# TensorE's program as a loop over pairs of groups, with operands laid at fixed places

## The diff under test

TensorE's main part becomes a hardware loop of four turns, each of two groups, on TensorE alone and without a hint to prefetch its body. Its operands must stand at fixed addresses, so GpSimd copies each group's slice of x and of the gathered weights to one of two places (`x_now`, `w2_now`). All of x is now turned before the first product, and the gather runs before it too. The second stage stands at the end of its own group, and each group's column sums are computed there. A mask's load waits for the product that last used its buffer (`acc_done`) in place of the conversion. The identity parts of W and of the weights are added by DVE and GpSimd in place of extra products. The last two samples are computed like the others; only the last mask comes in two halves, and ScalarE converts one slice of each of the last two. Lines of the diff that only remove, and blank lines, are mostly left out.

```diff
-        acc = [pb(f"acc{n}", [P, D]) for n in range(BG)]
-        mix = [pb(f"mix{n}", [P, D]) for n in range(2)]
-        gat = [pb(f"gat{n}", [P, D]) for n in range(2)]
+        ones_w = sgn[:, 0, :]
+        x_now = sb("x_now", [P, 2, T, P])
+        w2_now = sb("w2_now", [P, 2, BG * C])
+        acc = pb("acc", [P, BG, D])
+        mix = pb("mix", [P, 2, D])
+        gat = pb("gat", [P, 2, D])
...
-            def load_mask(b):
+            sp.dma_start(w_in, w_v).then_inc(w_landed, 16)
+            for n in range(2):
+                sp.dma_start(x_in[:, n, :], x_v[n, :, :]).then_inc(x_landed[n], 16)
+            for b in range(B - 1):
                 if b >= SLOTS:
-                    sp.wait_ge(signs, b - SLOTS + 1)
+                    sp.wait_ge(acc_done, b - SLOTS + 1)
                 sp.dma_start(raw[:, b % SLOTS, :], mask_v[b, :, :]).then_inc(mask_landed[b % SLOTS], 16)
-            def store(g):
+            sp.wait_ge(acc_done, B - SLOTS)
+            for n in range(2):
+                lo = 2 * D * n
+                sp.dma_start(raw[:, SLOTS - 1, lo:lo + 2 * D], mask_v[B - 1, :, lo:lo + 2 * D])\
+                    .then_inc(half_landed[n], 16)
+            for g in range(LAST):
                 sp.wait_ge(y_ready, g + 1)
                 sp.dma_start(out_v[g, :, :], y[:, g, :]).then_inc(stored, 16)
-            sp.dma_start(w_in, w_v).then_inc(w_landed, 16)
-            sp.dma_start(x_in[:, 0, :], x_v[0, :, :]).then_inc(x_landed[0], 16)
-            for b in range(B - 2):
-                load_mask(b)
-                if b == 2:
-                    sp.dma_start(x_in[:, 1, :], x_v[1, :, :]).then_inc(x_landed[1], 16)
-            for n, (j, lo, hi) in enumerate(PIECES):
-                sp.wait_ge(signs, B - SLOTS - BG + j + 1)
-                sp.dma_start(raw[:, BG + j, lo:hi], mask_v[BG * LAST + j, :, lo:hi]).then_inc(piece_landed[n], 16)
-            for g in range(LAST):
-                store(g)
-            sp.wait_ge(y_ready, LAST + 1)
+            sp.wait_ge(y_ready, G)
             sp.dma_start(out_v[LAST, 0:P - S, :], y[0:P - S, LAST, :]).then_inc(last_stored, 16)
-            sp.wait_ge(y_ready, LAST + 2)
-            sp.dma_start(out_v[LAST, P - S:P, 0:HALF], y[P - S:P, LAST, 0:HALF]).then_inc(last_stored, 16)
-            sp.wait_ge(last_stored, 48)
+            sp.wait_ge(y_ready, G + 1)
+            sp.dma_start(out_v[LAST, P - S:P, :], y[P - S:P, LAST, :]).then_inc(last_stored, 16)
+            sp.wait_ge(last_stored, 32)
             sp.wait_ge(stored, 16 * LAST)
...
+            nc.gpsimd.memset(ones_w, 0.0).then_inc(ones_w_zero, 1)
+            pool.wait_ge(ones_w_zero, 1)
+            ones_tp = ones_w.rearrange("p (t o) -> p t o", t=T)
+            nc.gpsimd.affine_select(out=ones_tp, in_=ones_tp, compare_op=ALU.not_equal, fill=1.0,
+                                    base=0, pattern=[[1, T], [-1, D]], channel_multiplier=T)\
+                .then_inc(ones_w_ready, 1)
+            pool.wait_ge(cw_landed, 16)
+            nc.gpsimd.tensor_scalar(cw[:, 0:C * C:C + 1], cw[:, 0:C * C:C + 1], 1.0, None, ALU.add)\
+                .then_inc(cw_ready, 1)
+            for g in range(G):
+                if g == 0:
+                    pool.wait_ge(xT_act, 2)
+                elif g == G // 2:
+                    pool.wait_ge(xT_act, 3)
+                    pool.wait_ge(xT_dve, 1)
+                if g >= 2:
+                    pool.wait_ge(mix_done, 2 * g - 2)
+                nc.gpsimd.tensor_copy(x_now[:, g % 2, :, :], xT[:, :, P * g:P * g + P]).then_inc(staged, BG // 2)
+                if g == 0:
+                    pool.wait_ge(w2_turned, 2)
+                if g >= 2:
+                    pool.wait_ge(y_ready, g - 1)
+                nc.gpsimd.tensor_copy(w2_now[:, g % 2, :].rearrange("p (b d) -> p b d", b=BG),
+                                      w2[:, BG * g:BG * g + BG, :]).then_inc(staged, BG // 2)
...
+            def copy_x(n, t, banks):
+                act.wait_ge(xtr_done, T * n + t + 2)
+                nc.scalar.activation(xT[:, t:t + 2, D * n:D * n + D], banks, ACT.Copy).then_inc(xT_act, 1)
+            copy_x(0, 0, mix[:, :, :])
+            copy_x(0, 2, gat[:, :, :])
+            copy_x(1, 0, acc[:, 0:2, :])
             act.wait_ge(bias_done, 1)
+            nc.scalar.activation(bias_all[:, :], gat[:, 0, :], ACT.Copy).then_inc(bias_ready, 1)
             def evacuate(b):
                 act.wait_ge(acc_done, b + 1)
+                return nc.scalar.activation(x1[:, b % SLOTS, :], acc[:, b % BG, :], ACT.Copy)
+            def convert_slice(b, t):
+                lo = D * t
+                return nc.scalar.activation(sgn[:, b % SLOTS, lo:lo + D], raw[:, b % SLOTS, lo:lo + D], ACT.Identity,
+                                            bias=minus_c[:, b:b + 1], scale=twice_c[:, b:b + 1])
+            for b in range(B - 4):
+                evacuate(b).then_inc(x1_ready, 1)
+            evacuate(B - 4)
+            act.wait_ge(mask_landed[SLOTS - 2], 16 * (B // SLOTS))
+            convert_slice(B - 2, T - 1).then_inc(x1_ready, 1)
             evacuate(B - 3)
+            act.wait_ge(half_landed[0], 16)
+            convert_slice(B - 1, 1).then_inc(x1_ready, 1)
+            evacuate(B - 2).then_inc(x1_ready, 1)
+            evacuate(B - 1).then_inc(x1_ready, 1)
...
+            dve.wait_ge(ones_w_ready, 1)
+            for t in range(0, T, 2):
+                dve.wait_ge(wT_done, t + 2)
+                nc.vector.tensor_tensor(wT[:, t:t + 2, :], acc[:, t:t + 2, :],
+                                        ones_w.rearrange("p (t o) -> p t o", t=T)[:, t:t + 2, :], ALU.add)\
+                    .then_inc(wT_ready, 1)
+            dve.wait_ge(xtr_done, 2 * T)
+            nc.vector.tensor_copy(xT[:, 2:T, D:2 * D], acc[:, 2:T, :]).then_inc(xT_dve, 1)
+            for n in range(2):
                 dve.wait_ge(gather_done, 1)
                 nc.vector.transpose(
                     w2[:, :, n * NCOND:n * NCOND + NCOND].rearrange("p b d -> p d b"),
+                    mix[:, n, :].rearrange("p (d c) -> p d c", c=C)).then_inc(w2_turned, 1)
+            def convert(b, t0, t1):
+                lo, hi = D * t0, D * t1
+                return nc.vector.tensor_scalar(sgn[:, b % SLOTS, lo:hi], raw[:, b % SLOTS, lo:hi],
+                                               twice_c[:, b:b + 1], minus_c[:, b:b + 1], ALU.mult, ALU.add)
+            def finish(g, p0, p1):
+                nc.vector.scalar_tensor_tensor(y[p0:p1, g, :], bias_all[p0:p1, :], gat[p0:p1, g % 2, 0:1],
+                                               mix[p0:p1, g % 2, :], ALU.mult, ALU.add).then_inc(y_ready, 1)
             dve.wait_ge(coeff_ready, 2)
+            for b in range(B - 1):
+                dve.wait_ge(mask_landed[b % SLOTS], 16 * (b // SLOTS) + 16)
+                convert(b, 0, T if b < B - 2 else T - 1).then_inc(signs, 1)
+                if b == BG:
+                    dve.wait_ge(bias_ready, 1)
+                if b % BG == 0 and b > 0:
+                    dve.wait_ge(mix_done, 2 * (b // BG))
+                    finish(b // BG - 1, 0, P)
+            dve.wait_ge(half_landed[0], 16)
+            convert(B - 1, 0, 1)
+            dve.wait_ge(half_landed[1], 16)
+            convert(B - 1, 2, T).then_inc(signs, 1)
+            dve.wait_ge(mix_done, 2 * G - 1)
+            finish(LAST, 0, P - S)
+            dve.wait_ge(mix_done, 2 * G)
+            finish(LAST, P - S, P)
...
         @block.tensor
         def _(pe):
             pe.wait_ge(ident_ready, 1)
             pe.wait_ge(w_landed, 16)
...
+            transpose_x(0, 0, mix[:, 0, :])
+            transpose_x(0, 1, mix[:, 1, :])
+            transpose_x(0, 2, gat[:, 0, :])
+            pe.wait_ge(onehot_ready, 1)
+            pe.wait_ge(coeff_ready, 2)
+            transpose_x(0, 3, gat[:, 1, :])
+            pe.wait_ge(x_landed[1], 16)
+            pe.wait_ge(wT_ready, 2)
+            for t in range(T):
+                transpose_x(1, t, acc[:, t, :])
             pe.wait_ge(xT_act, 2)
+            nc.tensor.matmul(gat[:, 0, :], ones[0:1, :], bias_row[:, :], start=True, stop=True).then_inc(bias_done, 1)
+            pe.wait_ge(cw_ready, 1)
             for n in range(2):
                 last = nc.tensor.matmul(
+                    mix[:, n, :], onehot[:, :, :].rearrange("n t b -> n (t b)"),
                     cw.rearrange("n (c d) -> n d c", c=C)[:, n * NCOND:n * NCOND + NCOND, :],
                     start=True, stop=True)
             last.then_inc(gather_done, 1)
+            def linear(g, j):
+                for t in range(T):
+                    nc.tensor.matmul(acc[S * t:S * t + S, j, :], x_now[:, g, t, S * j:S * j + S], wT[:, t, :],
+                                     start=True, stop=False)
+            def signed(g, j):
+                for t in range(T):
+                    last = nc.tensor.matmul(acc[S * t:S * t + S, j, :], x_now[:, g, t, S * j:S * j + S],
```

(251 more changed lines are left out.)

18 lines of the change are left out of this document (removed).

## The computation

```python
def first(x, W, b, coeff, mask):
    output = jnp.einsum('bsi,oi->bso', x, W) + b
    sign = (2 * mask - 1).astype(x.dtype)
    diff = jnp.einsum('bsi,bio->bso', x, sign)
    return output + diff * coeff[:, None, None]

def second(x, weights, condition):
    W = weights[condition]                     # 16 matrices of 32 x 32
    return jnp.einsum('bct,bcd->bdt', x, W)

x = x + first(x, L0_cond_W, L0_cond_b, condB_coeff, mask)
x = x + second(x, L1_cond_weights, itok_B_0_15)
```

## The kernel as it stood

| what | before |
|---|---|
| time, median of 3 runs | 99.8 us (99.69 to 99.96) |
| time of the profiled execution | 99.79 us |
| span in its profile | 98.0 us |
| TensorE matmul busy | 82.3 us (84%) |
| DVE busy | 56.7 us (58%) |
| ScalarE busy | 27.3 us (28%) |
| GpSimd busy | 4.0 us (4%) |
| mask loads on the chain that ended last | 54% of the span |
| HBM traffic | 36.77 MB read, 2.10 MB written, 397 GB/s over the span |
| TensorE clock granted | 0.999 of full speed |

### Profiler output for the unedited kernel

One profiled execution on the slowest core, in us unless ns is written; L12 is line 12 of the kernel. 1 busy time (PEld: TensorE's weight loads), 2 busy tenths in 40 slices (PEclk: granted clock), 3 DMA queues, 4 the chain that ended last, 5 costly groups with the idle time before them and its releaser, 6 DMA issues.

```text
span 98.0 us, 1604 instructions
## 1 busy us (share of the span) xinstructions
PE 82.3 (84%) x678; PEld 30.2 (31%) x678; DVE 56.7 (58%) x62; ACT 27.3 (28%) x44; POOL 4.0 (4%) x8
## 2 busy tenths in 40 slices
PE   0069969999999999999998798779877987799960
PEld 0068952212833272323331131112111221123410
DVE  5022379429298508976556655675557555853860
ACT  0502241302623311222422222222222222227720
POOL 3000000003900000000000000000000000000000
PEclk9999999999999999999999999999999999999999
DMA  1999999999999999999999999999999999999974
GB/s 33 391 406 425 425 421 421 421 415 421 411 428 428 421 425 421 408 425 421 415 425 428 415 421 421 421 421 411 415 418 428 425 421 421 411 400 390 395 300 130
DMA packets 6876, 38.96 MB, mean 398 GB/s; under 512 B 805, under 2 KB 1125, under 8 KB 2646
## 3 DMA queue, kind: packets, MB, share of 16 engines
q1 hardware_dynamic: 6784, 38.77, 96.4%
q10 hardware_dynamic: 86, 0.10, 0.3%
HBM read 36.77 MB, written 2.10 MB: 397 GB/s over the span
## 4 chain that ended last, share of the span: by engine, by line
DMA 59%; PE 29%; DVE 8%; issue 1%; DVEq 1%
DMA raw<-in_mask_Bx4096x_ik_dram 54%; PE acc L391 7%; DVE sgn L282 6%; PE acc L386 5%; DMA x<-in_L_cond_W_dram 5%; PE gat L433 4%; PE acc L350 2%; PE acc L347 2%; PE mix L365 2%; PE mix L406 2%; PE acc L365 1%; PE acc L348 1%; DVE y L300 1%; PE mix L423 1%; PE gat L365 1%
## 5 line engine op out<-in xcount | busy, mean ns | idle before, releaser
L282 DVE TENSOR_SCALAR sgn<-raw,twice_c,minus_c 128x2048 f32<-128x2048 int32 x30 | 39.7, 1342 | 18.6 <-DMA raw<-in_mask_Bx4096x_ik_dram 18.6
L391 PE MATMUL acc<-sgn,xT 128*32 128x512 f32 (+1 forms) x256 | 33.6, 590 | 5.7 <-DVE sgn L282 5.7
L386 PE MATMUL acc<-wT,xT 128*32 128x512 f32 (+1 forms) x256 | 32.8, 586 | 0.9 <-DVE xT L270 0.9
L209 ACT ACTIVATE x<-acc 128x512 f32<-128x512 f32 x31 | 18.5, 598 | 51.3 <-PE acc L391 51.2
L391 PEld LDWEIGHTS acc<-sgn,xT 128*32 128x32 f32 x256 | 7.1, 109 | 28.3 <-DVE sgn L282 19.4
L386 PEld LDWEIGHTS acc<-wT,xT 128*32 128x32 f32 x256 | 8.0, 110 | 20.1 <-issue 20.0
L406 PE MATMUL mix<-x,w2r 128*32 128x512 f32 x62 | 8.4, 594 | 0.0
L347 PE MATMUL acc<-ident,x 128*128 128x128 f32 x8 | 2.7, 429 | 5.9 <-DMA x<-in_L_cond_W_dram 5.9
L300 DVE SCALAR_TENSOR_TENSOR y<-bias_all,w2r,mix 128x512 f32<-128x512 f32 (+1 forms) x8 | 5.9, 743 | 1.9 <-PE mix L406 1.9
L177 POOL TENSOR_TENSOR w2r<-w,ident_c 128x1024 f32<-128x1024 f32 x1 | 3.2, 3212 | 22.0 <-DVE w L295 22.0
L347 PEld LDWEIGHTS acc<-ident,x 128*128 128x128 f32 x8 | 2.2, 323 | 5.8 <-issue 5.8
(11 more groups left out here) (47 smaller groups left out, 33.7 us busy)
## 6 DMA issues: line engine op xcount, KB each, us to landing
raw<-in_mask_Bx4096x_ik_dram SPq DMA_DIRECT2D x30, 1024.0 KB, 18.5
sgn<-in_x_dram SPq DMA_DIRECT2D x2, 1024.0 KB, 11.1
out_dram<-y SPq DMA_DIRECT2D x7, 256.0 KB, 9.0
raw<-in_mask_Bx4096x_ik_dram SPq DMA_DIRECT2D x3, 512.0 KB, 17.4
x<-in_L_cond_W_dram SPq DMA_DIRECT2D x1, 1024.0 KB, 5.0
raw<-in_mask_Bx4096x_ik_dram SPq DMA_DIRECT2D x1, 256.0 KB, 17.6
raw<-in_mask_Bx4096x_ik_dram SPq DMA_DIRECT2D x2, 128.0 KB, 17.4
out_dram<-y SPq DMA_DIRECT2D x1, 192.0 KB, 2.1
```

The lines of the kernel that those rows point to most:

```text
L209: nc.scalar.activation(x1[:, b % SLOTS, :], acc[j][:, :], ACT.Copy).then_inc(x1_ready, 1)
L282: nc.vector.tensor_scalar(sgn[:, b % SLOTS, :], raw[:, b % SLOTS, :], twice_c[:, b:b + 1], minus_c[:, b:b + 1], ALU.mult, ALU.add).then_in ...
L386: nc.tensor.matmul(bank[S * t:S * t + S, 0:w], x_of(g, j, t), wT[:, D * t + lo:D * t + lo + w], start=True, stop=False)
L391: return nc.tensor.matmul(bank[S * t:S * t + S, 0:w], x_of(g, j, t), sgn[:, slot, D * t + lo:D * t + lo + w], start=False, stop=True)
```

## Timing with the edit

The edit cost 1.2% of the run time.

| what | before | after |
|---|---|---|
| time, median | 99.8 us (99.69 to 99.96, 4 runs) | 101.0 us (100.81 to 101.12, 4 runs) |
| profiled execution: time, span | 99.79 us, 98.0 us | 100.81 us, 98.6 us |
| TensorE matmul busy | 82.3 us | 85.5 us |
| GpSimd busy | 4.0 us | 20.9 us |
| last conversion ends (DVE) | 92.54 us | 92.54 us |

The changed kernel takes 1.0122 times the time of the kernel before (95% interval 1.0107 to 1.0137): 1.2 us slower. The spans of the four runs after were 98.6 to 98.9 us, those of 13 runs of the kernel before 97.8 to 98.2 us.

A forecast was written before the change was run, and what follows sets the result against it. Mask loads paced the old kernel; TensorE's late start, 8.7 us groups and three jumps were to end products at 97.1 to 100.7 us. Adding 4.8 and 1.8 us led to a forecast of 103.6 us, range 100.2 to 107.0.

The forecast's parts named there:

- the jump: TensorE's loop jumps back three times before group 7's products, each estimated at 1.8 to 3 us on TensorE's path.
- its bound by the loads: Mask loads at 2.485 us each set the pace; this bound put the last products at 93.6 us.
- what follows: After the last products: evacuation, second stage, addition and store, together 4.8 us.
- its own sum: Products end at 97.1 to 100.7 us; 4.8 us more gives a 102 to 105.5 us span; time 1.8 us above.
- The step on the loads: Mask loads called for by finished products come later, but up to seven masks (17 us) stay queued, so no starving.
- The step on TensorE's own pace: TensorE's first sample at about 25.6 us, group 0 at 30.8 us, then 8.7 us a group.
- The group's sum: TensorE's group of four: 7.7 us of matmuls plus about 1.0 us waiting for the last evacuation, 8.7 us.
- strongest way to a faster time: Instructions at hand for jumps, TensorE catching up and simpler last samples costing nothing give 99.3 us; faster given 7%.

## Review

### Why the prediction was right and wrong

The direction was right: slower, with 101.0 us inside the range of 100.2 to 107.0 us. The size was not: a loss of 3.8 us was forecast and 1.2 us came. The main cause of the 1.2 us is that the last two samples are finished in a plainer way: with that change alone the old kernel went from 99.73 to 100.50 us, 0.77 us.

The step that failed is the jump. The prediction gave each of three jumps of TensorE's loop 1.8 to 3 us on TensorE's path, by the landing time of a small store, and said that TensorE had no slack left to catch up. Measured: nothing. The distance between the column sums of two groups is 8.60 us whether a jump lies between them or not, and the kernel with the loop written out took 101.17 us against 101.0 us. No fetch took place either: the instruction queue moved its one packet at 28 to 29 us, before the first jump at about 39 us, and none behind it, while the written-out form moved five, the last of them after 86 us. The Trainium skill, "Runtime: NRT & Kernel Launch", Instruction fetch mechanics, says that a taken branch whose target is not in the current window of two pages forces a fetch of the target page before execution goes on, and gives TensorE's store as 128 KiB, 2048 instructions. The trace agrees with a body that stays held: it has 296 matmul and weight-load records (a quarter of 592 of each kind, both kinds together) and twenty waits, and no packet moved at a jump. The jump was priced as a fetch, and no fetch was needed.

With the jumps at nothing, the prediction's own terms give 93.6 us for the last products (its bound by the loads), 4.8 us for what follows and 1.8 us from span to time: 100.2 us, the lower end of its range. Measured were 93.7 us, 4.9 us and 2.2 us. So the range held the result by its edge without jumps, and not by the forecast mechanism. The forecast of 103.6 us itself stands just below its own sum, which gives 103.7 to 107.3 us.

The step on the loads was right: called for by products, they do not starve. With that condition alone the old kernel took 99.77 us against 99.73 us, and in the changed kernel the DMA never paused until the masks were in.

The step on TensorE's own pace was right in its total. The prediction put the end of sample 0 at 25.6 us, that of group 0 at 30.8 us and a group at 8.7 us; measured were 24.0 us, 29.2 us and 8.60 us. The group's sum had 1.0 us for a wait on an evacuation and nothing for the column sum; in the chain the column sum takes 0.31 us, and about 0.55 us is left for the wait (8.60 us less nine runs of 0.86 us and the column sum). TensorE gained 1.34 us a group on the masks and had caught up by 62.7 us, when it waited for a converted mask again. The last products ended at 93.66 us, set by the last mask, and not by TensorE's late start.

The prediction's strongest way to a faster time (99.3 us) had three conditions: jumps find their instructions at hand, TensorE catches up, and the simpler last samples cost nothing. The first two were met; the third failed, and is the main cause named above. The old kernel converts an eighth of a mask last (0.41 us), with few of the last sample's products left behind it, and its addition for 96 rows began at 94.11 us. The new one converts half a mask last (0.81 us), all four signed products of the last sample (eight matmul records, 1.07 us) wait for it, and the addition began at 95.02 us.

The second cause is the column sum, which the new order puts behind the last signed products: moved ahead of them in the last group, the time of the changed kernel with its loop written out fell from 101.17 to 100.81 us. The prediction's sum left it out.

What remains is 0.31 us (100.81 us against the 100.50 us of the old kernel with the plain last samples, with equal spans of 98.6 us; 0.27 us when each is taken against the old kernel on its own chip). It lies outside the span: time minus span is about 1.8 us in the kernel before, 1.9 us there with the plain last samples, and 2.2 us in every form of the new kernel. Neither the loop nor GpSimd's copies make it: without the loop the time was 101.17 us, without loop and copies 101.13 us, and 2.2 us stayed in both. Its cause is open. The three parts, 0.77, 0.36 and 0.31 us, are differences in a row, so they add up to the written-out form's 1.44 us by construction; the first two were measured by an edit of their own.

### What to carry to other kernels

Where the last landing of data sets the end, look first at what must be done behind it: splitting the last block into small pieces, and taking everything that doesn't need it out of the way, was worth 1.1 us here (0.77 and 0.36 us), while a late start of TensorE was made good at no cost that shows, since its groups took 8.60 us against 9.94 us for their masks. A loop's jump is to be read from the distance between equal instructions on either side of it, and from whether an instruction packet moves at it; and where no row prices a cost, the sum without it should be carried along as a case of its own (here 100.2 us). Before work is moved in a loop, ask what was running during each wait: the column sum and three second products were hiding an evacuation, and with them moved ahead in every group the kernel took 108.2 us.

### What the runs showed of the hardware

A jump back over 296 matmul and weight-load records, without a prefetch hint and with the DMA engines busy throughout, took no time that the trace shows (8.60 us a group with and without it), and no instruction packet moved at it. Only the first jump, at about 39 us, is read by such a distance; behind the second and third TensorE waits for masks within the group, and they show only that no packet moved.

The granted clock of TensorE fell in the changed kernel for some microseconds. The windows view of that kernel (stretch, its us, busy us and count of PE, PEld, DVE, ACT and POOL, then PEclk, DMA share and GB/s):

```profile
15.00:17.00 2.00, 2.00 (x5) 0.59 (x4) 1.23 (x1) 0.83 (x2) 0.00 (x0) 1.00 1.03 430
17.00:19.70 2.70, 2.70 (x4) 0.41 (x2) 0.00 (x0) 0.00 (x0) 0.00 (x0) 0.77 0.98 410
19.70:22.20 2.50, 1.97 (x9) 0.20 (x8) 2.36 (x3) 0.00 (x0) 0.31 (x1) 0.57 1.01 423
22.20:25.00 2.80, 2.06 (x20) 0.68 (x24) 2.80 (x3) 0.60 (x1) 2.80 (x3) 1.00 1.01 421
```

A mean of 0.57 says that most of that stretch ran at 1.2 GHz in place of 2.4 GHz. Before it fell, TensorE had been busy with the turning of x, the bias and the gather. The first linear products then took 1.93 us for their eight records, against 1.06 us elsewhere, but TensorE waited for the first converted mask until 22.94 us anyway. The kernel with its loop written out shows 0.61 from 22 to 26 us, and the same kernel with the last column sum moved ahead, an equal program up to there, kept 1.00 in its profile, so the fall is not fixed by the program. It had no part in the outcome: the four runs of the latter took 100.78 us at a mean clock of 1.00 and 100.64 to 100.86 us at 0.98.
